# Reordering the work ahead of the first tile of a two-layer RWKV kernel

**Profile.** How to read it: one execution, slowest core, us unless ns; L and a number is a source line. 1 busy time by engine, 2 the same in 40 slices (tenths; PEclk the granted TensorE clock), 3 DMA queues, 4 the chain that set the end, 5 groups by cost and what they waited for, 6 DMA issues and landing times. The chain is left out here.

```text
span 1034.4 us, 13864 instructions
## 1 busy us (share of the span) xinstructions
PE 947.9 (92%) x5232; PEld 656.7 (63%) x5232; DVE 672.2 (65%) x1143; ACT 306.5 (30%) x470; POOL 300.3 (29%) x196
## 2 busy tenths in 40 slices
PE   3986899999999999999999999999999999989567
PEld 2674478755867578755867578755867578646534
DVE  3326873789448873789478974788458874778340
ACT  2043123441044313431144314331144314232101
POOL 0423321343015431343015431343015431341000
PEclk9697699999999999999999999999999999989768
DMA  9200000000000001300011110000000000000000
GB/s 353 99 0 1 0 2 1 0 1 1 0 0 0 0 1 60 138 2 2 1 41 42 41 43 1 1 1 21 0 0 0 0 22 1 1 0 22 1 1 20
DMA packets 4768, 23.74 MB, mean 23 GB/s; under 512 B 560, under 2 KB 1200, under 8 KB 2544
## 3 DMA queue, kind: packets, MB, share of 16 engines
q1 hardware_dynamic: 4720, 23.08, 5.9%
HBM read 20.98 MB, written 2.10 MB: 22 GB/s over the span
## 5 line engine op out<-in xcount | busy, mean ns | idle before, releaser
L251 POOL TENSOR_TENSOR MX<-MX,XA 128x1024 f32<-128x1024 f32 x40 | 86.8, 2178 | 280.5 <-DVE MX L933 179.0
L283 POOL TENSOR_TENSOR PR<-RB,KB 128x512 f32<-128x512 f32 x80 | 98.6, 1243 | 138.3 <-PE EX L622 57.9
L622 PE MATMUL EX<-PR,CONST 128*128 128x512 f32 x160 | 87.6, 649 | 14.1 <-DVE QB L978 6.8
L978 DVE TENSOR_TENSOR QB<-EX,VB 128x512 f32<-128x512 f32 x112 | 77.0, 688 | 34.7 <-PE EX L622 31.8
L1058 DVE TENSOR_TENSOR ST<-EX,CONST 128x512 f32<-128x512 f32 x64 | 41.9, 687 | 53.8 <-PE EX L632 53.5
L277 POOL TENSOR_TENSOR PR<-RB,KB 128x512 f32<-128x512 f32 x16 | 37.8, 2380 | 126.6 <-DVE SQ L886 90.8
L987 DVE TENSOR_REDUCE RD<-QB 128x64 f32<-128x512 f32 (+2 forms) x104 | 71.4, 686 | 3.6
L310 POOL TENSOR_TENSOR X<-X,MX 128x1024 f32 (+1 forms) x8 | 18.9, 2361 | 175.9 <-DVE MX L1001 175.9
L505 PE MATMUL PT<-MX,Wk 128*128 128x256 f32 x256 | 65.5, 403 | 0.0
L505 PE MATMUL PO<-MX,Wfk 128*128 128x256 f32 x256 | 60.6, 392 | 4.2 <-DVE MX L900 4.2
L514 PE MATMUL PO<-Wo,XM 128*128 128x512 f32 x128 | 59.5, 619 | 4.0 <-DVE XM L1102 4.0
(11 more groups left out here) (132 smaller groups left out, 1800.2 us busy)
## 6 DMA issues: line engine op xcount, KB each, us to landing
Wk<-squares SPq DMA_DIRECT2D x2, 1024.0 KB, 7.3
Wv<-squares SPq DMA_DIRECT2D x2, 1024.0 KB, 8.8
Wr<-squares SPq DMA_DIRECT2D x2, 1024.0 KB, 8.1
Wg<-squares SPq DMA_DIRECT2D x2, 1024.0 KB, 9.0
Wo<-squares SPq DMA_DIRECT2D x2, 1024.0 KB, 11.4
Wfk<-squares SPq DMA_DIRECT2D x2, 1024.0 KB, 12.3
Wfr<-squares SPq DMA_DIRECT2D x2, 1024.0 KB, 13.3
Wfv<-squares SPq DMA_DIRECT2D x2, 1024.0 KB, 14.2
```

What stands on the lines that cost most here:

```text
L251: nc.gpsimd.tensor_tensor(mx[:, :, :, :], mx[:, :, :, :], XA[:, :, :, 1:T + 1], ALU.add).then_inc(s["mixed"], 1)
L283: nc.gpsimd.tensor_tensor(o[:, :].rearrange("p (k t s) -> p k t s", t=h, s=h), r.unsqueeze(3).broadcast_to(shape), k.unsqueeze(2).broadcas ...
L622: last = nc.tensor.matmul(EX[c % 2][:, :], HEAD, PR[BUFFER[c]][:, :], start=True, stop=True)
L978: nc.vector.tensor_tensor(out[:, :].rearrange("p (k t s) -> p k t s", t=h, s=h), EX[c % 2][:, :].rearrange("p (k t s) -> p k t s", t=h, s= ...
```

**Timings so far.**

- median of 3 runs: 1026.38 us (1025.95 to 1028.07)
- profiled execution: 1036.21 us, span 1034.4 us
- PE busy: 947.9 us (92%)
- DVE busy: 672.2 us (65%)
- ACT, POOL busy: 306.5 us (30%), 300.3 us (29%)
- mean granted TensorE clock: 0.952
- PE busy in 60 to 80, 80 to 100, 100 to 120, 120 to 140, 140 to 160 us: 15.88, 13.65, 16.93, 17.01, 20.00 us
- granted clock in the same stretches: 0.96, 0.70, 0.72, 0.68, 1.00

**Task.**

```python
xa = ln(x) * ln1_w + ln1_b
sx = shift(xa) - xa                      # row before (or the state's) minus row
t  = tanh((xa + sx * maa_x) @ maa_w1)    # 5 groups of 32
xw, xk, xv, xr, xg = (xa + sx * (maa_j + t_j @ maa_w2[j]) for j in ...)
w = exp(-exp(time_decay + tanh(xw @ td_w1) @ td_w2))
r, k, v = xr @ Wr, xk @ Wk, xv @ Wv
g = silu(xg @ Wg)
def step(s, (r_t, k_t, v_t, w_t)):       # per head, s is 16 x 16
    a = outer(k_t, v_t)
    return a + w_t[:, None] * s, r_t @ (u * a + s)
out = scan(step, s0, (r, k, v, w))
x1 = x + (groupnorm(out) * gn_w + gn_b) * g @ Wo
xc = ln(x1) * ln2_w + ln2_b;  sx2 = shift(xc) - xc
return x1 + sigmoid((xc + sx2*fr) @ Wfr) * (relu((xc + sx2*fk) @ Wfk)**2 @ Wfv)
```

**Change tried.** Ahead of the loop, and only there:

- ScalarE computes a root of one column first of all, so that the root table is in place; VectorE's `start_layer(0)` (STATE and HEADU) comes behind the first tile's normalising.
- TensorE's K projection is in two halves around the second `mix_r_g`. `turn_a(1)` comes before R, V and G, and writes to the EX banks in place of PM.
- R is projected ahead of V, into PO in place of PM. `hidden(1, 0)` comes between V and G.
- VectorE does `difference_a(1, 0)` ahead of `scale_level(0, 0)`, `scale_level(0, 1)` and the first pairs.
- ScalarE's list follows: root of the second tile ahead of the copy of K, `weight_a(1)` from EX, then R and its halves, V, `hidden_tanh(1)`, and the gate.

```diff
--- before.py
+++ after.py
@@ -165,6 +165,9 @@
         KTS = [flat(SQ), KT[:, :, :].rearrange("p c t -> p (c t)")]
         FGATE = flat(MX[2])
 
+        def channels_in_ex(g):
+            return EX[g // 2][:, g % 2 * BT:(g % 2 + 1) * BT]
+
         def kt_rows(j, c):
             return KTS[j % 2][:, c * P:(c + 1) * P]
 
@@ -326,11 +329,12 @@
                 act.wait_ge(s["stats_ready"], event)
                 nc.scalar.activation(RSTD[:, lo:hi], MEANVAR[:, lo:hi, 1], ACT.Sqrt, bias=EPS).then_inc(s["std_ready"], 1)
 
-            def weight_a(m, l):
+            def weight_a(m, l, channels=None):
 
                 act.wait_ge(s["turned_a"], m + 1)
                 for g in range(G):
-                    last = nc.scalar.activation(XA[:, g, :, 1:T + 1], PM[:, g * BT:(g + 1) * BT].rearrange("p (b t) -> p b t", b=B), ACT.Identity,
+                    src = PM[:, g * BT:(g + 1) * BT] if channels is None else channels(g)
+                    last = nc.scalar.activation(XA[:, g, :, 1:T + 1], src.rearrange("p (b t) -> p b t", b=B), ACT.Identity,
                                                 scale=VEC[:, l, V_LN1W, g:g + 1], bias=VEC[:, l, V_LN1B, g:g + 1])
                 last.then_inc(s["weighted_a"], 1)
 
@@ -368,9 +372,9 @@
                 act.wait_ge(s["v_ready"], m + 1)
                 nc.scalar.activation(VB[:, :], PT[:, :], ACT.Copy).then_inc(s["v_copied"], 1)
 
-            def take_r(m):
+            def take_r(m, src=PM):
                 act.wait_ge(s["r_ready"], m + 1)
-                nc.scalar.activation(RB[0][:, :], PM[:, :], ACT.Copy).then_inc(s["r_copied"], 1)
+                nc.scalar.activation(RB[0][:, :], src[:, :], ACT.Copy).then_inc(s["r_copied"], 1)
 
             def take_gate(m):
                 act.wait_ge(s["g_ready"], m + 1)
@@ -471,26 +475,28 @@
                 if lp is not None:
                     hidden_tanh(p)
 
+            act.wait_ge(s["tiles_done"], 1)
+            nc.scalar.activation(RSTD[:, 0:1], RD[:, 0:1], ACT.Sqrt)
             act.wait_ge(s["const_loaded"], 32)
             act.wait_ge(s["vec_loaded"], 16)
             deviations(1, B, 2 * B)
             weight_a(0, 0)
             hidden_tanh(0)
             decay_hidden_tanh(0)
+            deviations(2, B, 2 * B)
             take_k(0)
             take_decay(0, 0)
+            act.wait_ge(s["mixed"], NF)
+            weight_a(1, 0, channels_in_ex)
+            take_r(0, PO)
+            copy_halves(0, 0)
+            copy_halves(0, 1)
             take_v(0)
-            take_r(0)
-            copy_halves(0, 0)
+            hidden_tanh(1)
             take_gate(0)
-            deviations(2, B, 2 * B)
-            copy_halves(0, 1)
-            act.wait_ge(s["mixed"], NF)
-            weight_a(1, 0)
             copy_halves(0, 2)
             take_vt(0)
             copy_halves(0, 3)
-            hidden_tanh(1)
             tiles(act, tile)
 
 
@@ -533,11 +539,11 @@
                         last = nc.tensor.transpose(out_ps(g)[:, b * T:(b + 1) * T], rows[:, b * E + g * P:b * E + (g + 1) * P], IDENT)
                 last.then_inc(done, 1)
 
-            def turn_a(m):
-                to_channels(m, lambda g: PM[:, g * BT:(g + 1) * BT], flat(SQ), s["normed_a"], s["turned_a"])
+            def turn_a(m, channels=lambda g: PM[:, g * BT:(g + 1) * BT]):
+                to_channels(m, channels, flat(SQ), s["normed_a"], s["turned_a"])
 
             def turn_c(n):
-                to_channels(n, lambda g: EX[g // 2][:, g % 2 * BT:(g % 2 + 1) * BT], flat(XM), s["normed_c"], s["turned_c"])
+                to_channels(n, channels_in_ex, flat(XM), s["normed_c"], s["turned_c"])
 
             def hidden(m, l):
                 pe.wait_ge(s["low_loaded"], (l + 1) * 5 * 16)
@@ -814,21 +820,23 @@
                 mix(0, f)
             decay_hidden(0)
             mix_r_g(0, 0)
+            project(0, 0, F_K, "Wk", PT, "k_ready", HALVES[0])
             mix_r_g(0, 1)
-            project(0, 0, F_K, "Wk", PT, "k_ready")
+            project(0, 0, F_K, "Wk", PT, "k_ready", HALVES[1])
             decay(0)
+            pe.wait_ge(s["mix_scaled"], 2 * NF)
+            turn_a(1, channels_in_ex)
+            project(0, 0, F_R, "Wr", PO, "r_ready")
             pe.wait_ge(s["k_copied"], 1)
             project(0, 0, F_V, "Wv", PT, "v_ready")
             pe.wait_ge(s["decay_done"], 1)
-            project(0, 0, F_R, "Wr", PM, "r_ready")
+            hidden(1, 0)
             pe.wait_ge(s["v_copied"], 1)
             project(0, 0, F_G, "Wg", PT, "g_ready")
             pe.wait_ge(s["r_copied"], 1)
-            turn_a(1)
             pe.wait_ge(s["state_done"], 1)
             sum_pairs(0, 0, 5)
             turn_v(0)
-            hidden(1, 0)
             sum_pairs(0, 5, 10)
             mix(1, F_W)
             sum_pairs(0, 10, 12)
@@ -1172,10 +1180,10 @@
             settle()
             history_a(True)
             mean_variance(A_ROWS)
-            start_layer(0)
             start_history()
             inverse(1, B, 2 * B)
             normalise(flat(SQ), A_ROWS, 0, s["normed_a"])
+            start_layer(0)
             difference_a(0, 0)
             for f in (F_W, F_K, F_V):
                 scale_mix(0, 0, f)
@@ -1187,16 +1195,16 @@
             sums(A_ROWS, XT)
             settle()
             mean_variance(A_ROWS)
-            scale_level(0, 0)
-            scale_level(0, 1)
             inverse(2, B, 2 * B)
             normalise(flat(SQ), A_ROWS, XT, s["normed_a"])
-            first_pairs(0, 0, 0, 2)
             dve.wait_ge(s["mixed"], NF)
             dve.wait_ge(s["k_ready"], 1)
             history_a(False)
             settle()
             difference_a(1, 0)
+            scale_level(0, 0)
+            scale_level(0, 1)
+            first_pairs(0, 0, 0, 2)
             first_pairs(0, 0, 2, 5)
             scale_level(0, 2)
             first_pairs(0, 0, 5, 7)
```

**Forecast.** It took a DVE, ACT and PE chain ahead of the tile loop as the bound. Gains of 3.8 + 6.2 + 3.8 = 13.8 us, with 1.5 us given back, led to 1014 us, range 1009 to 1019.

**Effect.** New time over old: 0.9855, so faster.

| | before | changed |
|---|---|---|
| median, first comparison | 1026.16 us (1024.24 to 1028.07, 4 runs) | 1010.68 us (1009.79 to 1015.96, 4 runs) |
| median, second comparison | 1028.78 us (1025.27 to 1034.51, 11 runs) | 1014.54 us (1008.17 to 1017.26, 6 runs) |
| profiled execution | 1036.21 us, span 1034.4 us | 1009.88 us, span 1008.1 us |
| mean granted clock of it | 0.952 | 0.971 |

The ratio is 0.9855 with a 95% interval of 0.982 to 0.9891, and 0.984 (0.9805 to 0.9876) in the second comparison: faster by 1.5 to 1.6%, 14.2 to 15.5 us. The forecast was 1014 us, between 1009 and 1019.

The account below looks back on a forecast made before the run.

Parts of the forecast that it names:

- The chain and the shift to the end: Ahead of the tile loop: a DVE, ACT and PE chain before every tile; an earlier first tile arrives at the end nearly whole.
- The pair sums 3.8 us sooner: On PE ahead of the pair sums: 1.9 + 1.8 + 4.1 - 4.0 = 3.8 us earlier.
- The shift, 6.2 us: On DVE: the second tile's shift and interpolation move under the projections, taking 6.2 us out of the pair chain.
- VectorE's wait of 3.80 us behind it: DVE's wait at 102.51 us, put down to PE having hidden(1,0) in front; claimed to go, 3.8 us.
- The hidden layer's charge, 4.0 us: On PE: hidden(1,0) comes ahead of the pair sums, 16 matmuls costing about 4 us at full clock.
- The start, 1.9 us: First normalising: with the root table loaded early and setup moved, the inverse follows the statistics about 1.9 us sooner.
- The wait of 1.75 us ahead of K: On PE: the wait for the scaled mix is filled by the first half of K, counted as 1.8 us.
- The wait of 4.12 us ahead of the second tile's transposes: On PE: this wait goes, since the second tile's norm is ready by the time of R; counted as 4.1 us.
- R ahead of V gives little: R early by itself gives little: only three products fit in their buffers before PE sums.
- Strongest way to the other side: Clock stays at half through R, V and G: three projections take 7 us more each, about 1034 us; chance of slower 0.03.
- 10.0 less 1.5: Pair chain: 6.2 and 3.8 us gained on DVE, 1.5 us given back for pairs meeting GpSimd's products and PE's V transposes.

Follow-up runs that it names:

- second two traces: Second profiled traces of the kernel before and of the changed kernel, nothing edited in either: 1030.62 us and 1015.87 us.

**Why the prediction was right, and which of its terms were not.**

The forecast was 1014 us (1009 to 1019) against 1026.4; measured were 1010.7 against 1026.2, and 1014.5 against 1028.8 in a second comparison. The main cause of the gain is that VectorE's shift and interpolation of the second tile left the chain of pair products, pair sums and reductions of the first tile. With the second tile's hidden layer (`hidden(1, 0)`, 16 matmuls) in its old place, the kernel took 1009.24 us with the shift ahead of the pairs and 1022.68 us with the shift between them: 13.4 us. Of these, 9.9 us lie directly in the stretch from the first pair sum to the end of the first tile's pairs (42.3 against 52.2 us); up to 2.1 us can be the clock, which rose later at the start of the slower trace. It is not the only cause: with the shift, the hidden layer and the second tile's norm all put back, the kernel still took 1020.74 us against 1028.43.

- **The chain and the shift to the end.** The prediction took the work ahead of the loop for a chain that every tile stands behind, and expected its gain to arrive at the end nearly whole. The path is right; the sizes met by some luck. It expected 12.3 us at the end of the first tile's pairs, and there they were 19.9 us in the first two traces (136.04 and 116.16 us) and 18.3 in the second two (133.88 and 115.54). The times gained 14.2 to 15.5 us. In the second two traces the spans differ by 14.7 us, so 3.6 of the 18.3 us were lost behind the pairs, where no edit reached: the stretch to the last tile's pairs took 809.4 us before and 810.8 changed, the rest 85.6 and 87.7. In the first two traces 6.4 us were won there instead. These stretches move with the clock from one execution to the next.
- **The pair sums 3.8 us sooner.** Too small: TensorE reached them 8.7 us sooner in the first two traces and 7.0 in the second two. Undone one at a time (the norm and transposes on top of the shift and the hidden layer), the parts measured 1.9 to 2.3 us for the start, 3.65 for the split of K, 3.7 for the norm and transposes, less 2.4 to 2.8 for the hidden layer that now stands ahead: together 6.5 to 7.2. The term that the sum lacked is K at the half clock, below.
- **The shift, 6.2 us, and VectorE's wait of 3.80 us behind it.** The shift was the right mechanism, sized too small, and the wait was given to the wrong cause. This step failed. The prediction put the 3.80 us down to where `hidden(1, 0)` stood in TensorE's order, and expected the move of `hidden(1, 0)` to remove them. But with only the hidden layer put back the kernel took 1009.24 us, no slower than the changed kernel, its pairs ended at 111.5 us in place of 115.5 to 116.2, and VectorE waited 0.34 us there. With the shift put back too it waited 3.09 us. The wait came from the shift: VectorE, busy with it for 7.2 us, left the pair sums unread, TensorE stood for 6.80 us, and so came to the hidden layer only when VectorE was already through. The shift alone is thus worth 7.2 us and 2.75 us of that wait, 9.9 together, where the prediction's two terms make 10.0: that sum was right.
- **What makes the shift slow there.** Its four interpolations take 4.06 us in the pair chain, beside GpSimd's products, and 1.68 us under the projections with GpSimd idle. The Trainium skill, "GPSIMD Engine Reference", section 1 (Specifications), has GpSimd's SBUF interfaces shared with VectorE, with contention for VectorE instructions with two SBUF inputs or in a 2-port mode. The traces agree, as the interpolations read two tensors in SBUF. The two normalisings, which read one, also slow down beside GpSimd's adds, from 1.00 to 2.24 us; no row shows in which mode they ran.
- **The hidden layer's charge, 4.0 us.** Its matmuls take 3.66 us ahead of the pair sums. With them put back the pair sums came 2.4 to 2.8 us sooner, as a wait of 1.16 us for the copy of V returned, and the pairs ended 4.1 to 4.7 us sooner. Part of that can be the clock, granted at 0.84 in that chain against 0.69 and 0.77. In time the intervals overlap (0.9731 to 0.9861 and 0.9805 to 0.9876), so no run shows that this move gained anything, and it may have cost some 4 us.
- **The start, 1.9 us.** Measured 1.83 us at the normalising (8.20 for 10.03). With the start put back the kernel took 1018.25 us, 3.7 us above the changed kernel's 1014.54 and 7.6 above its 1010.68, and the pairs ended 3.2 to 3.8 us later. The prediction lacked a part of this: eight matmuls in the pair chain take 3.78 us in all three traces with the old start and 1.99 to 2.44 us in the seven with the new one. Why is not shown, nor what the rest of the time is. The Trainium skill, "ScalarE: Activation LUTs", section "What ACT_TABLE_LOAD costs", gives about 1283 ns for a load; the row here has 1.28 us.
- **The wait of 1.75 us ahead of K.** It was filled, as forecast. What the prediction left out is the clock: without the split the granted clock falls to 0.50 behind this wait and K takes 9.56 to 9.70 us; with it, it stays at 1.0 and K takes 7.44. TensorE gained 3.65 us at the first pair sum, but only 1.75 us at the end of the pairs and nothing in time (1014.86 us with K in one piece, 1014.54 with the split). The Trainium skill, "TensorE: Matmul & The Clock Gate", Part 1: "the default state is throttled, and activity releases the throttle." The traces of the changed kernel agree: eight matmuls of the hidden layer take 3.75 us at the start and 1.89 us behind the dense projections.
- **The wait of 4.12 us ahead of the second tile's transposes.** It went, as forecast. Put back on top of the shift and the hidden layer, norm and transposes cost 3.7 us at the pair sums, counted from the start of K, and 2.1 us at the end of the pairs, where the chain ran at a granted clock of 0.82 against 0.74. In time nothing shows: 1020.74 us against 1022.68.
- **R ahead of V gives little.** Nothing contradicts it: with V in front again the kernel took 1010.96 us.
- **Strongest way to the other side, the clock staying at half through the projections.** It went the other way: 1.0 from 36 to 80 us in both traces of the changed kernel.

The chain itself became 11.2 to 11.4 us shorter, where 10.0 less 1.5 was forecast: 9.9 us by the shift, about 3 us by TensorE at full clock in the first pair sums and in the eight matmuls named above, less 1.7 to 1.8 us by the hidden layer's move. So at the end of the pairs the parts add up to the 18.3 us of the second two traces; the sum of the prediction came near the time because its missing terms (K's clock, the clock in the chain) and the 3.6 us lost behind the pairs went against each other. In time the parts can't be added up: each was measured against a granted clock that steps at other places in each kernel. Not tried were R into PO by itself, and the start and the split of K undone together.

**What to carry to other kernels.**

When one engine shares its time between a latency chain (product, sum, reduce, repeat) and work for the next tile, take the next tile's work out of the chain first: it costs its own time, the slower rate beside the other engine, and the waits that it sets off on the others. A wait that is named after the instruction in front may stem from what held that engine up before it; ask when that instruction could have run in its list before moving it. And time won by TensorE ahead of a chain paced by another engine can shrink on the way: 3.65 us by the split of K were 1.75 us at the end of the chain, and not to be seen in the time.

**What was not expected of the hardware.**

- A wait of 1.75 us between two groups of small matmuls was followed by a fall of the granted clock to 0.50 in all three traces that had it (both of before, and K in one piece), and by none in the seven that had half of K in it. Yet a wait of 2.00 us (for the copy of V, behind dense matmuls) had no such effect.
- The time of one unchanged kernel spans 1024.1 to 1036.4 us, in step with the mean granted clock of the execution (0.967 to 0.952). Differences below 3 us needed traces as well as times, and even then stayed open.
- The granted clock reads 1.00 up to about 26 us although eight matmuls of 256 columns take 3.75 us there and 1.89 us later. The durations are the better witness for the start of a program.
